# A two-layer graph kernel: the second convolution's products begin at row block 6, by halves of the first column

## The chip, the cores and the metric

One core of a Trainium2 chip (trn2). The metric is the device time of one execution in microseconds, and the median of the runs is what counts.

## The reference

The input is x (8192 x 128) and a dense adjacency matrix A (8192 x 8192, fp32, 256 MB). With `d = 1/sqrt(rowsum(M))`, `lap(M, x) = d * (M @ (d * x))`:

```python
z  = leaky_relu(lap(A, x) @ W1 + b1, 0.1)
d2 = |z_i|^2 + |z_j|^2 - 2 z @ z.T
S  = exp(-sqrt(max(d2, 0) + 1e-10) / 2), only the 4 largest of each row kept
out = layernorm(x + lap(S + A, x) @ W2 + b2)
```

So A is needed twice: for the first convolution, and again for the second one, whose row sums (and so its scaled input, here y2 = d2 * x) are known only once a row's four neighbours have been found.

## The kernel before

The rows are cut into 64 row blocks of 128 and into 8 groups ("supers") of 8 blocks, 1024 rows. A is read as 64 tiles of 1024 x 1024, each in two halves of 2 MB.

- First convolution, from 0 to about 1070 us: tiles are loaded, summed by VectorE and multiplied by TensorE; then z is computed and split in an upper and a lower part, since TensorE works in a reduced fp32 format and three passes of split parts restore the precision.
- Search, 64 row blocks: in `search` TensorE makes the scores of 128 rows against all 8192 (8 chunks into PSUM), ScalarE copies them to SBUF, VectorE finds the eight largest values (`top_values`, L955) and their places (`top_places`, L959). After every 8 blocks a chain of small steps of VectorE and ScalarE (`squared_distances` to `inverse_roots`) makes d2 of the group; GpSimd scales x with it (`scale_x`, L581), SP stores it to memory as y2 (`store_group`, L432) and loads the next x (`next_group`).
- Pieces: from row block LAG = 12 on, each block also carries one half tile of the second convolution. SP loads it in four quarters (`load_quarters`), ScalarE casts an upper part (`upper_piece`), GpSimd subtracts for the lower part (`lower_pieces`), TensorE multiplies after each pair of score chunks (`piece`, L1307). Half tile w stands in block w + LAG. Two halves make a product of one tile of A with one group of y2, which VectorE adds to `conv2_t` (`follow`, L970). `conv2_t` was cleared ahead (L567). The y2 group of a column is loaded from memory into `y2_now` and split into `y2_h` and `y2_l`. 52 blocks carry 26 of the 32 tiles of the first four columns.
- After the search: the 6 tiles left (LAGGED) in 24 units of 1 MB, four a tile, then 8 groups (one for each 1024 output rows) of 16 units, four tiles (j = 0 to 3) of the last four columns. Tiles j = 0 and 2, and all lagged tiles but the first two, are split in an upper and a lower part by ScalarE (`upper_unit`, L757) and VectorE (`lower_unit`, L1027); the others are multiplied in plain fp32. Units have six slots, so SP loads unit u (`load_unit`, L495) when unit u - 6 has been multiplied.
- Neighbours: once the last y2 group is stored, GpSimd gathers the four neighbours' y2 rows of each row, 32 indirect DMAs a group (L609), into two buffers. ScalarE weights them (`weight`, L769), VectorE adds the four (`pair_near` L1039, `sum_near` L1046), and TensorE turns the sum into the group's PSUM place (`turn`, L1372). Then VectorE adds everything (`totals`, L1056), TensorE applies W2 (`dense`, L1383), and a norm and a store follow.

All engines run orders written out by hand, with semaphores between them; within a group the unit k (0 to 15) sets where a step stands. Before the change ScalarE weights 8 rows at each of k = 4 to 7, VectorE sums at k = 9, TensorE turns at k = 11 (`GROUP_UNITS - 5`) and applies W2 for the group before at k = 1.

```python
LAG = PER + 4                        # 12; PER = 8, HALF = 4
BEHIND = (BLOCKS - LAG) // 2         # 26
LAGGED = EARLY * SUPERS - BEHIND     # 6
if u == 11:
    store_group(SUPERS - 1)
WEIGHT_AT = {k: 8 for k in range(UNITS_OF, 2 * UNITS_OF)}
```

## Time and profile before

| | us |
|---|---|
| median of 3 runs (lowest, highest) | 2795.06 (2793.22, 2796.98) |
| profiled execution, its own time | 2798.25 |
| its span, first to last instruction | 2796.4 |
| TensorE busy | 2568.3 (92%) |
| VectorE busy | 2307.3 (83%) |
| ScalarE busy | 1286.4 (46%) |
| GpSimd busy | 912.0 (33%) |
| DMA | 702.96 MB, 251 GB/s over the span |

Busy shares are means over stages with different limits, so they don't tell what a stage waits for. In rows of the timeline the first number is the start in us from the span's start, the second the duration, then the engine, the line, the operation, and output <- input with their shapes; what stands in brackets is the time that the engine was idle before, and what ended it. PE is TensorE, DVE VectorE, ACT ScalarE, POOL GpSimd, SPq SyncE's DMA queue.

### The profile page before, as it was taken

The page shows a single profiled execution, that of the slowest core. Times are in us where ns is not written, and L with a number is a line of the kernel's source. Part 1 is how long each engine was busy: PE and PEld are TensorE (multiplying, and loading weights), DVE is VectorE, ACT ScalarE, POOL GpSimd, SP SyncE. Part 2 cuts the span into 40 slices and gives each one's busy share as a digit, 9 for nine tenths or more (in the row PEclk, how much of TensorE's full clock was granted, in tenths as well). Part 3 has the DMA queues.
Part 4 walks back from the last instruction along what each step waited for, and adds up shares of the span by engine and source line. Part 5 has one row for each costly group of instructions (what it writes and reads, how often), then busy time and mean ns, then how long its engine had stood idle before and what let it go on. Part 6 is the DMA issues. An engine that isn't in the chain of part 4 may idle for free.

```text
span 2796.4 us, 25361 instructions
## 1 busy us (share of the span) xinstructions
PE 2568.3 (92%) x10010; PEld 1668.1 (60%) x10010; DVE 2307.3 (83%) x1039; ACT 1286.4 (46%) x1576; POOL 912.0 (33%) x711
## 2 busy tenths in 40 slices
PE   0578898899999998989999999999999997999998
PEld 0234343344678886556777777777777755666665
DVE  6878888888678877999999999999999975545555
ACT  0000000000466665446666767676767645444644
POOL 0000000000000000003555655555555638888860
PEclk9999999999999999999999999999999999999999
DMA  9899999998789981003343343434343489899996
GB/s 401 370 422 393 399 381 402 407 392 338 298 322 360 370 339 64 1 1 111 114 128 114 120 128 114 128 120 130 113 128 116 133 310 370 326 369 351 375 365 230
DMA packets 108408, 702.96 MB, mean 251 GB/s; under 512 B 14099, under 2 KB 28483, under 8 KB 65283
## 3 DMA queue, kind: packets, MB, share of 16 engines
q1 hardware_dynamic: 98786, 680.14, 64.2%
q0 software_dynamic: 9504, 21.22, 2.2%
q8 instruction: 79, 1.29, 0.2%
q14 instruction: 39, 0.31, 0.0%
HBM read 692.83 MB, written 8.47 MB: 251 GB/s over the span
## 4 chain that ended last, share of the span: by engine, by line
PE 52%; DVE 7%; POOL 4%; DMA 3%; ACT 1%; issue 1%; SPq 0%; ACTq 0%; DVEq 0%; POOLq 0%
PE score_ps L1262 23%; PE prod_ps L1307 10%; PE prod_ps L1322 9%; PE prod_ps L1214 6%; POOL gathered L609 4%; DVE top_at L959 3%; DVE top L955 3%; PE score_ps L1255 3%; DMA unit_raw<-adj_tiles 2%; PE score_ps L1383 1%; ACT unit_upper L757 0%; PE prod_ps L1372 0%; DMA y_rows<-x_y 0%; DMA ring<-adj_tiles 0%; ACT gathered L769 0%
## 5 line engine op out<-in xcount | busy, mean ns | idle before, releaser
L573 POOL TENSOR_TENSOR lower_quarters<-quarters,upper_piece 128x512 fp32r<-128x512 f32 x416 | 530.3, 1297 | 416.6 <-ACT upper_piece L697 416.6
L609 POOL DMA_INDIRECT gathered<-y_rows,top_at x256 | 341.9, 1336 | 92.6 <-issue 77.7
L1136 PE MATMUL prod_ps<-ring,y 128*128 128x512 f32 x672 | 309.6, 619 | 58.9 <-DMA ring<-adj_tiles 57.7
L724 ACT COPY scores_odd<-score_ps 128x1024 f32<-128x1024 f32 x256 | 259.4, 1016 | 209.5 <-PE score_ps L1262 190.5
L1262 PE MATMUL score_ps<-z_h 128*128 128x512 f32 x1024 | 353.8, 427 | 0.0
L724 ACT COPY scores_even<-score_ps 128x1024 f32<-128x1024 f32 x256 | 259.4, 1016 | 204.8 <-PE score_ps L1262 191.3
L1027 DVE TENSOR_TENSOR unit_lower<-unit_raw,unit_upper 128x2048 fp32r<-128x2048 f32 x80 | 182.2, 2290 | 199.3 <-ACT unit_upper L757 199.0
L812 DVE TENSOR_TENSOR half_sum<-ring 128x4096 f32<-128x4096 f32 x57 | 252.2, 4425 | 102.6 <-DMA ring<-adj_tiles 102.5
L1262 PE MATMUL score_ps<-z_l,z_h 128*128 128x512 f32 x1024 | 323.4, 397 | 0.0
L1262 PE MATMUL score_ps<-z_h,z_l 128*128 128x512 f32 x1024 | 317.8, 392 | 0.0
L955 DVE MAX8 top<-scores_odd 128x8 f32<-128x8192 f32 x32 | 278.1, 8691 | 28.1 <-ACT scores_odd L724 28.1
L955 DVE MAX8 top<-scores_even 128x8 f32<-128x8192 f32 x32 | 278.1, 8691 | 13.4 <-ACT scores_even L724 11.9
L959 DVE FIND_INDEX8 top_at<-top,scores_even 128x8 uint32<-128x8192 f32 x32 | 277.9, 8685 | 0.0
L959 DVE FIND_INDEX8 top_at<-top,scores_odd 128x8 uint32<-128x8192 f32 x32 | 277.9, 8684 | 0.0
L907 DVE TENSOR_TENSOR lower_ring<-ring,upper_ring 128x2048 fp32r<-128x2048 f32 x112 | 250.0, 2285 | 25.9 <-ACT upper_ring L653 25.8
L1136 PEld LDWEIGHTS prod_ps<-ring,y 128*128 128x128 f32 x672 | 131.5, 199 | 231.9 <-issue 186.8
L653 ACT CAST upper_ring<-ring 128x2048 fp32r<-128x2048 f32 x112 | 208.3, 1908 | 109.8 <-DMA ring<-adj_tiles 54.0
L627 ACT COPY conv_t<-prod_ps 128x1024 f32<-128x1024 f32 x28 | 28.4, 1012 | 484.3 <-PE prod_ps L1136 484.3
L557 POOL DMA_DIRECT2D d_row<-d_rows x1 | 0.6, 556 | 727.5 <-DVE d_rows L915 727.5
L697 ACT CAST upper_piece<-quarters 128x512 fp32r<-128x512 f32 x416 | 237.5, 622 | 0.0
L757 ACT CAST unit_upper<-unit_raw 128x2048 fp32r<-128x2048 f32 x80 | 150.7, 1902 | 170.4 <-DMA unit_raw<-adj_tiles 170.3
L1322 PE MATMUL prod_ps<-unit_raw,y_late 128*128 128x512 f32 x512 | 222.5, 592 | 0.0
(139 smaller groups left out, 3872.1 us busy)
## 6 DMA issues: line engine op xcount, KB each, us to landing
ring<-adj_tiles SPq DMA_DIRECT2D x170, 2048.0 KB, 9.7
unit_raw<-adj_tiles SPq DMA_DIRECT2D x152, 1024.0 KB, 7.6
quarters<-adj_tiles SPq DMA_DIRECT2D x208, 512.0 KB, 4.0
park<-adj_tiles SPq DMA_DIRECT2D x14, 2048.0 KB, 9.7
x_y<-x_part SPq DMA_DIRECT2D x12, 512.0 KB, 3.8
y<-x_part SPq DMA_DIRECT2D x8, 512.0 KB, 10.6
work<-d_row POOLq DMA_DIRECT2D x8, 512.0 KB, 7.8
y_rows<-x_y SPq DMA_DIRECT2D x8, 512.0 KB, 5.4
```

The costliest lines, as they stand in the source:

```text
L573: nc.gpsimd.tensor_tensor(lower_quarters[:, b, at_c], quarters[:, b, at_c], upper_pieces[i % UP][:, :].bitcast(fp32), ALU.subtract).then_i ...
L609: nc.gpsimd.indirect_dma_start(gathered[g % 2][:, k, b * F:(b + 1) * F], None, y2_rows, bass.IndirectOffsetOnAxis(ap=near[:, g * PER + b, ...
L697: nc.scalar.copy(upper_pieces[i % UP][:, :], quarters[:, i // PB, i % PB * PCOLS:(i % PB + 1) * PCOLS]).then_inc(s_upiece, 1)
L724: nc.scalar.copy(scores[t % 2][:, c * SB:(c + 1) * SB], score_ps[:, c % 2 * SB:(c % 2 + 1) * SB]).then_inc(s_evac, 1)
L812: nc.vector.tensor_tensor(half_sum[:, :], tile_half(n, 0), tile_half(n, 1), ALU.add).then_inc(s_summed, 1)
L907: nc.vector.tensor_tensor(lower_slot(v, q * 2 * SB, 2 * SB), whole_slot(v, q * 2 * SB, 2 * SB), upper_slot(v, q * 2 * SB, 2 * SB).bitcast( ...
L955: nc.vector.max(top[:, t, :], scores[t % 2][:, :]).then_inc(s_top, 1)
L959: nc.vector.max_index(top_at[:, t, :], top[:, t, :], scores[t % 2][:, :]).then_inc(s_at, 1)
L1136: last = nc.tensor.matmul(place(c * BANK), stationary(b), moving(b * SB + c * BANK), start=start and b == 0, stop=stop and b == HALF - 1)
L1262: last = nc.tensor.matmul(score_ps[:, n % 4 * BANK:(n % 4 + 1) * BANK], still[:, t * P:(t + 1) * P], moving[:, n * BANK:(n + 1) * BANK], s ...
L1307: last = nc.tensor.matmul(prod_ps[:, at_ps + at_c:at_ps + at_c + BANK], still[:, h, b * F:(b + 1) * F], moving[:, at_c:at_c + BANK], start ...
L1322: ins = nc.tensor.matmul(prod_ps[:, at_ps:at_ps + BANK], still[:, (k * 2 + b) * F:(k * 2 + b + 1) * F], moving[:, b * SB + c * BANK:b * SB ...
```

## The change

Pieces begin at row block 6 (LAG = HALF + 2), so 58 blocks carry 29 tiles, and three tiles (12 units) are left for after the search in place of six. For this:

- The chain that makes d2 is cut in nine parts instead of eight (`CHAINS`): rows 0 to 3 of group 0, rows 4 to 7, and then groups 1 to 7. The first is finished by VectorE inside block 3, with ScalarE's roots and exponential in block 4 and ahead of block 5.
- The first column is taken by halves: half tiles w = 0 to 7 are the first halves of all eight row tiles, w = 8 to 15 the second halves. Each of these is a product of its own. The first eight are copied to `conv2_t` by ScalarE (`first_product`) at the head of block w + 7, so that it isn't cleared beforehand; the other eight are added by VectorE, as all later ones.
- The y2 of groups 0 and 1 is split straight from `x_y2`, the buffer in which it was made, and only groups 2 and 3 go through `y2_now`. SP's loop is written out, with `store_group` and `next_group` two half tiles apart.
- After the search the store of the last y2 group stands at unit 9 instead of 11, the loads of late y2 at 7 and 11 instead of 9 and 13.
- In groups 0 and 1 the weights stand at k = 12 to 15 and the sums and the turn at k = 15; later groups keep k = 4 to 7, 9 and 11. The dense product of the group before stands at k = 2 instead of 1.

```diff
-    LAG = PER + 4
+    LAG = HALF + 2
...
+    CHAINS = [(0, HALF), (HALF, PER)] + [(g * PER, (g + 1) * PER) for g in range(1, SUPERS)]
+
+    def piece_tile(w):
+        return (w % SUPERS, 0, w // SUPERS) if w < PERIOD else (w // 2 % SUPERS, w // PERIOD, w % 2)
+
+    def piece_product(w):
+        return w if w < PERIOD else PERIOD + (w - PERIOD) // 2
...
-    WEIGHT_AT = {k: 8 for k in range(UNITS_OF, 2 * UNITS_OF)}
...
+    def weights_at(g):
+        return GROUP_UNITS - UNITS_OF if g < 2 else UNITS_OF
+
+    def near_at(g):
+        return GROUP_UNITS - 1 if g < 2 else 2 * UNITS_OF + 1
+
+    def turn_at(g):
+        return GROUP_UNITS - 1 if g < 2 else 3 * UNITS_OF - 1
...
             for u in range(RAW_SLOTS, len(UNITS)):
+                if u == 7:
+                    load_late(EARLY, SUPERS - 1)
                 if u == 9:
-                    load_late(EARLY, SUPERS - 1)
+                    store_group(SUPERS - 1)
                 if u == 11:
-                    store_group(SUPERS - 1)
-                if u == 13:
                     sp.wait_ge(s_y2st, 16 * SUPERS)
                     load_late(SUPERS - 1, SUPERS)
-                if u == 15:
+                if u == 12:
                     load_x(0)
                     load_x(1)
...
-            pool.wait_ge(s_prod_half, 2 * PROD2)
-            nc.gpsimd.memset(conv2_t[:, :], 0.0).then_inc(s_zeroed, 1)
...
+            def first_product(w):
+                ii = piece_tile(w)[0]
+                m = piece_product(w) + PROD2
+                act.wait_ge(s_piece, (w + 1) * PIECES)
+                act.wait_ge(s_added, m)
+                nc.scalar.copy(conv2_t[:, ii * SB:(ii + 1) * SB], prod_ps[:, m % 2 * SB:(m % 2 + 1) * SB]).then_inc(s_added, 1)
...
             for t in range(BLOCKS):
+                if t == HALF + 1:
+                    degree_root(0)
+                if 0 <= t - LAG - 1 < SUPERS:
+                    first_product(t - LAG - 1)
...
+                if t == HALF - 1:
+                    dve.wait_ge(s_at, t + 1)
+                    keep_similarities(0)
+                    degrees(0)
+                    inverse_roots(0)
...
-                if g >= 0 and k == GROUP_UNITS - 5:
+                if g >= 0 and k == turn_at(g):
                     turn(g)
-                if g >= 1 and k == 1:
+                if g >= 1 and k == 2:
                     dense(g - 1, 0, PER)
```

Three places of the order show the moves that the prediction speaks of. The first is ScalarE at the head of a row block with pieces; `scores` rows are the copies of two chunks. Before:

```order
L724 COPY scores_odd<-score_ps 128x1024 x2
L697 CAST upper_piece_119<-quarters 128x512
L697 CAST upper_piece_120<-quarters 128x512
L724 COPY scores_odd<-score_ps 128x1024 x2
L697 CAST upper_piece_117<-quarters 128x512
L697 CAST upper_piece_118<-quarters 128x512
L724 COPY scores_even<-score_ps 128x1024 x2
L697 CAST upper_piece_119<-quarters 128x512
L697 CAST upper_piece_120<-quarters 128x512
```

In the change, at the first such place:

```order
L745 COPY scores_even<-score_ps 128x1024 x2
L703 CAST upper_piece_117<-quarters 128x512
L703 CAST upper_piece_118<-quarters 128x512
L735 COPY conv_t<-prod_ps 128x1024
L745 COPY scores_odd<-score_ps 128x1024 x2
L703 CAST upper_piece_119<-quarters 128x512
L703 CAST upper_piece_120<-quarters 128x512
L745 COPY scores_odd<-score_ps 128x1024 x2
L703 CAST upper_piece_117<-quarters 128x512
L703 CAST upper_piece_118<-quarters 128x512
```

One copy of a product (`conv_t<-prod_ps`) stands between the casts of the block before and the first copies of scores of the next.

The second is SP after the search, from the load of unit 9 (before) and of unit 6 (in the change) on; `y_rows<-x_y` is the store of the last y2 group, `y_late` the loads of late y2. Before:

```order
L499 DMA y_late<-y_rows 128x24x128
L495 DMA unit_raw_102<-adj_tiles 128x2048
L495 DMA unit_raw_103<-adj_tiles 128x2048
L432 DMA y_rows<-x_y_88 128x8x128
L495 DMA unit_raw_104<-adj_tiles 128x2048
L495 DMA unit_raw_99<-adj_tiles 128x2048
L499 DMA y_late<-y_rows 128x8x128
L495 DMA unit_raw_100<-adj_tiles 128x2048
L495 DMA unit_raw_101<-adj_tiles 128x2048
L505 DMA y_stage<-x_part 128x1024
```

In the change:

```order
L500 DMA unit_raw_99<-adj_tiles 128x2048
L504 DMA y_late<-y_rows 128x24x128
L500 DMA unit_raw_100<-adj_tiles 128x2048
L500 DMA unit_raw_101<-adj_tiles 128x2048
L456 DMA y_rows<-x_y_88 128x8x128
L500 DMA unit_raw_102<-adj_tiles 128x2048
L500 DMA unit_raw_103<-adj_tiles 128x2048
L504 DMA y_late<-y_rows 128x8x128
L500 DMA unit_raw_104<-adj_tiles 128x2048
L510 DMA y_stage<-x_part 128x1024
L510 DMA x_y_88<-x_part 128x1024
```

The store moved from between units 10 and 11 to between units 8 and 9, and the wait for it, with the second load of late y2, from between 12 and 13 to between 10 and 11.

The third is ScalarE in group 0: casts of split units, and the weights (`gathered`). Before:

```order
L757 CAST unit_upper_111<-unit_raw_99 128x2048
L757 CAST unit_upper_112<-unit_raw_100 128x2048
L757 CAST unit_upper_113<-unit_raw_101 128x2048
L757 CAST unit_upper_114<-unit_raw_102 128x2048
L769 ACTIVATE gathered_97<-gathered_97,top 128x128 x32
L757 CAST unit_upper_111<-unit_raw_101 128x2048
L757 CAST unit_upper_112<-unit_raw_102 128x2048
L757 CAST unit_upper_113<-unit_raw_103 128x2048
L757 CAST unit_upper_114<-unit_raw_104 128x2048
L757 CAST unit_upper_111<-unit_raw_103 128x2048
```

In the change:

```order
L787 CAST unit_upper_111<-unit_raw_101 128x2048
L787 CAST unit_upper_112<-unit_raw_102 128x2048
L787 CAST unit_upper_113<-unit_raw_103 128x2048
L787 CAST unit_upper_114<-unit_raw_104 128x2048
L799 ACTIVATE gathered_97<-gathered_97,top 128x128 x32
L787 CAST unit_upper_111<-unit_raw_103 128x2048
L787 CAST unit_upper_112<-unit_raw_104 128x2048
L787 CAST unit_upper_113<-unit_raw_99 128x2048
L787 CAST unit_upper_114<-unit_raw_100 128x2048
```

The weights of group 0 stood between the casts of tile j = 0 and those of j = 2; now they stand behind those of j = 2, ahead of the casts of group 1.

## Rows read from the trace of the kernel before

**Rows 1.** Windows by stage: length, each engine's busy us and count, granted clock, DMA.
```profile
1306.40:2256.20 949.80, 949.80 (x4490) 693.36 (x4488) 918.65 (x215) 646.71 (x853) 538.67 (x420) 1.00 0.39 121
2256.20:2338.00 81.80, 73.28 (x255) 46.87 (x254) 64.26 (x34) 38.39 (x25) 41.57 (x20) 1.00 1.02 396
...
2363.70:2376.00 12.30, 0.03 (x1) 0.03 (x1) 0.05 (x1) 11.32 (x34) 9.25 (x11) 0.59 0.63 236
2376.00:2405.10 29.10, 28.68 (x97) 18.29 (x98) 20.33 (x10) 12.51 (x7) 24.23 (x17) 0.94 0.75 273
2405.10:2732.70 327.60, 320.11 (x1151) 203.15 (x1151) 170.73 (x233) 161.97 (x294) 247.93 (x196) 0.99 0.96 365
...
2285.70:2338.00 52.30, 45.65 (x191) 34.87 (x190) 41.55 (x22) 33.26 (x19) 39.68 (x19) 1.00 1.02 399
```

**Rows 2.** Timeline of VectorE in the search: searches of blocks 0, 11, 13, 63, one addition.
```profile
1096.72 8.70 DVE L955 MAX8 top<-scores_even 128x8 f32<-128x8192 f32 x1 [10.47 <-ACT scores_even L724]
...
1288.37 8.68 DVE L955 MAX8 top<-scores_odd 128x8 f32<-128x8192 f32 x1
...
1325.06 8.70 DVE L955 MAX8 top<-scores_odd 128x8 f32<-128x8192 f32 x1 [1.12 <-ACT scores_odd L724]
1333.67 1.20 DVE L970 TENSOR_TENSOR conv_t<-conv_t,prod_ps 128x1024 f32<-128x1024 f32 x1
...
2256.17 8.69 DVE L955 MAX8 top<-scores_odd 128x8 f32<-128x8192 f32 x1 [1.12 <-ACT scores_odd L724]
```

**Rows 3.** Timeline of ScalarE: the head of block 14, and the last table load.
```profile
1324.92 1.14 ACT L697 CAST upper_piece<-quarters 128x512 fp32r<-128x512 f32 x2
1327.34 1.02 ACT L724 COPY scores_even<-score_ps 128x1024 f32<-128x1024 f32 x1 [1.27 <-PE score_ps L1262]
...
2268.12 1.28 ACT L714 ACT_TABLE_LOAD   x1
```

**Rows 4.** Timelines of SP and GpSimd at the last y2 store; the page's DMA issues.
```profile
2281.56 0.43 SPq L432 DMA_DIRECT2D y_rows<-x_y  x1
...
2292.83 2.82 POOL L609 DMA_INDIRECT gathered<-y_rows,top_at  x1 [14.93 <-DMA y_rows<-x_y]
...
y_rows<-x_y SPq DMA_DIRECT2D x8, 512.0 KB, 5.4
```

**Rows 5.** Windows of 32 gathers each, columns as in rows 1 (GpSimd only gathers).
```profile
2292.80:2360.30 67.50, 62.15 (x245) 45.38 (x244) 48.12 (x25) 34.30 (x19) 57.76 (x32) 1.00 1.02 404
2360.30:2411.40 51.10, 38.37 (x133) 24.67 (x132) 23.81 (x12) 24.25 (x40) 41.36 (x32) 0.87 0.75 273
2411.40:2458.70 47.30, 45.87 (x163) 27.76 (x162) 22.93 (x36) 23.65 (x47) 37.67 (x32) 1.00 0.98 370
sum 165.90, PE 146.39 PEld 97.81 DVE 94.86 ACT 82.20 POOL 136.79; mean PE 48.80 PEld 32.60 DVE 31.62 ACT 27.40 POOL 45.60
```

**Rows 6.** Line views: all gathers, what GpSimd waited for, subtractions from 2292.8 to 2458.7.
```profile
L609 POOL DMA_INDIRECT gathered<-y_rows,top_at x256: 940/944/3033, 2292.8 to 2711.5; - x128
...
  issue: 77.7, 255
...
L1027 DVE TENSOR_TENSOR unit_lower<-unit_raw,unit_upper x32: 2281/2291/2340, 2292.5 to 2455.5; 128x2048 fp32r<-128x2048 f32 x32
```

**Rows 7.** Timelines in group 0: its last gather, the weights, TensorE's next split product, the sums.
```profile
2359.10 0.94 POOL L609 DMA_INDIRECT gathered<-y_rows,top_at  x1 [0.30 <-issue]
...
2364.68 9.45 ACT L769 ACTIVATE gathered<-gathered,top 128x128 f32<-128x128 f32 x32 [20.26 <-DMA gathered<-y_rows,top_at]
...
2375.97 2.08 PE L1322 MATMUL prod_ps<-unit_upper,y_late_h 128*128 128x512 f32 x4 [12.31 <-ACT unit_upper L757]
...
2380.36 2.29 DVE L1039 TENSOR_TENSOR gathered<-gathered 128x2048 f32<-128x2048 f32 x1
2382.68 1.23 DVE L1046 TENSOR_TENSOR near_sum<-gathered 128x1024 f32<-128x1024 f32 x1
```

**Rows 8.** Timelines in group 2: first half of the weights, TensorE at tile j = 2.
```profile
2464.02 4.79 ACT L769 ACTIVATE gathered<-gathered,top 128x128 f32<-128x128 f32 x16
...
2486.52 1.48 PE L1322 MATMUL prod_ps<-unit_upper,y_late_h 128*128 128x512 f32 x4
```

More of the change, by code:

```diff
@@ L64, in resnorm_graph_kernel @@
     Y2_SPLIT_NO = {j: n for n, (u, j) in enumerate(sorted(Y2_SPLIT_AT.items()))}
-    WEIGHT_AT = {k: 8 for k in range(UNITS_OF, 2 * UNITS_OF)}
-    WEIGHED = {k: sum(WEIGHT_AT.get(i, 0) for i in range(k)) for k in range(GROUP_UNITS + 1)}
+    WEIGHTS = PER * K // UNITS_OF
+    def weights_at(g):
[4 more added lines that the diff above has]
+        return GROUP_UNITS - 1 if g < 2 else 3 * UNITS_OF - 1
     def parts(g):
@@ L481, in _ @@
-            gg = EARLY - 1
-            load_quarters(gg * PERIOD + 1, gg, 1)
-            store_group(2 * gg)
-            next_group(2 * gg + 1)
-            with sp.Fori(gg * SUPERS + 1, BEHIND) as q:
-                for h in range(2):
-                    load_quarters(q * 2 + h, gg, h)
+            for w in range(2 * BEHIND):
+                g = w // PER - 1
+                if g >= 0 and w % PER == 0:
+                    store_group(g)
+                if g >= 0 and w % PER == 2:
+                    next_group(g + 1)
+                load_quarters(w)
+                gg = (w + 1) // PERIOD
+                if gg >= 2 and w % PERIOD == PERIOD - 1:
+                    load_y2(gg, 0)
+                if gg >= 2 and w % PERIOD == 0:
+                    load_y2(gg, 1)
@@ L988, in degrees, with positive_distances @@
-            def degrees(g):
-                dve.wait_ge(s_deg, g * 3 + 1)
-                nc.vector.tensor_tensor(small[:, 0, :], small[:, 3, :], row_sum[:, g * PER:(g + 1) * PER],
+            def positive_distances(n):
+                first, last = CHAINS[n]
+                dve.wait_ge(s_dist, n * 2 + 1)
+                nc.vector.tensor_scalar(dist[:, 0, 0:last - first], dist[:, 0, 0:last - first], 0.0, EPS_DIST,
+                                        ALU.max, ALU.add).then_inc(s_dist, 1)
@@ new lines, in keep_similarities, with degrees @@
+            def keep_similarities(n):
+                first, last = CHAINS[n]
+                dve.wait_ge(s_exp, n * 2 + 2)
+                nc.vector.tensor_reduce(small[:, 3, 0:last - first], dist[:, 1, 0:last - first], X, ALU.add).then_inc(s_deg, 1)
+                nc.vector.tensor_copy(sim[:, first:last, :], dist[:, 1, 0:last - first])
+            def degrees(n):
+                first, last = CHAINS[n]
+                dve.wait_ge(s_deg, n * 3 + 1)
+                nc.vector.tensor_tensor(small[:, 0, 0:last - first], small[:, 3, 0:last - first], row_sum[:, first:last],
@@ L1105, in _ @@
                 if u % UNITS_OF == UNITS_OF - 1 and UNITS_OF <= u < LAG_UNITS + UNITS_OF:
-                    follow(u // UNITS_OF - 1 + BEHIND + LAG // 2)
-                if g >= 0 and k == 9:
+                    i = u // UNITS_OF - 1
+                    dve.wait_ge(s_udone, (i + 1) * UNITS_OF)
+                    follow(BESIDE + i, UNITS[i * UNITS_OF][1])
+                if g >= 0 and k == near_at(g):
                     pair_near(g)
@@ L1342, in raw_unit @@
                     still = y2_late[:, (gg - EARLY) * SB:(gg - EARLY + 1) * SB]
-                return unit_pass(u, still, unit_raw[u % RAW_SLOTS], first, k == UNITS_OF - 1 and (q < LAGGED or gg == SUPERS - 1),
+                return unit_pass(u, still, unit_raw[u % RAW_SLOTS], first, k == UNITS_OF - 1 and (q < LAGGED or gg == SUPERS - 1 and turn_at(ii) < GROUP_UNITS - 1),
                                  chunks)
```

223 lines of the change are left out of this document (107 added, 116 removed).

## The prediction

> **What bounds the kernel now.** I read the windows by stage first, then the chain of waits, then the timelines of the engines at the two seams that the change touches. The reader is to see three stretches. In the search (to 2256.2) TensorE is busy all the time and VectorE nearly so [rows 1, 2]: without product pieces a row block takes VectorE's 17.42 us (from 1096.72 to 1288.37, 11 blocks), with pieces TensorE's 18.62 us (from 1325.06 to 2256.17, 50 blocks). After it, up to 2338.0, 24 lagged products run beside transfers that fill all queues (396 GB/s) [rows 1]. Then eight groups of 16 products follow, 54.6 us each when nothing is amiss (327.6 us for six), at a DMA share of 0.96 [rows 1].
>
> Beside these groups GpSimd gathers near rows, 32 gathers for a group, without a pause: 255 of the 256 wait only for issue, 0.305 us each [rows 6]. TensorE waits for them once: in group 0 ScalarE stands 20.26 us before the weights, the casts queue behind it, and TensorE idles 12.31 us [rows 7]. By group 2 the weights start without a wait [rows 8]. So before the change gathers are early by a little from group 2 on, and whatever shortens the lagged stretch uses up this lead.
>
> I count from A, the start of the last top-eight search, 2256.17. The end is A + 540.2.
>
> **Search.** Pieces begin at block 6 in place of 12, so six blocks go from 17.42 to 18.62 us: 6 x 1.20 = +7.2 us [rows 2]. The similarities of rows 0 to 3 are now finished inside block 3, where VectorE sets the pace. It waits there for a root of ScalarE behind a table load of 1.28 us [rows 3]; with the small operations, and what they cost elsewhere subtracted, I take 2.3 us, between 0 (hidden) and 5. Search: **+9.5**, so A becomes 2265.7.
>
> The eight copies of ScalarE stand at the head of a block, where it idles 1.27 us [rows 3]; a copy of this size takes 1.02 there, so the cover holds by 0.25 us. If it failed, 8 x 1.02 = 8 us. The second eight products bring a 1.20 us addition in each block, not in every second: 17.42 + 1.20 = 18.62, just TensorE's pace, and VectorE has 1.12 us idle in the other blocks before and after to absorb small operations [rows 2]. So nothing, at most 2 us. Clearing the sum held up nobody: zero. On SP the stores and loads of the y2 groups now stand two tiles apart, so that the load does not block behind its store; TensorE never waited there, so zero too. The reading of y2 from x's own buffer for the first two columns takes out two loads that nobody waited for.
>
> **The gathers' start.** GpSimd's first gather needs the last y2 group in memory. GpSimd is idle for 14.93 us before it, so the scaling of that group ended at 2277.90; but SP issues the store at 2281.56, since it stands behind the load that waits for the fifth lagged product, and the first gather starts at 2292.83, A + 36.7 [rows 4]. In the change the store is two loads earlier, behind the third product, so the scaling sets it: 3.7 us sooner. The landing took some 10 us behind queued loads, where such stores usually take 5.4 [rows 4]; fewer are queued now. So 3.7 to 8.7 us sooner, and I take 6.2: A + 30.5.
>
> **Their pace.** The median gather takes 0.944 us, the least 0.940, and 0.305 of issue come ahead of it [rows 6]. The first 96 would need 90.6 + 28.9 = 119.5 us, but took 165.9, while VectorE was busy 94.86 us [rows 5, 6]. That is 46.4 us more, or 0.49 us for each us of VectorE; single gathers take up to 3.03 [rows 6]. By the Trainium skill, page "SBUF — State Buffer", section "SBUF: two separate sides", the port pair that VectorE and GpSimd share is an exclusive lock, and a DMA from GpSimd waits for its descriptors until a VectorE operation that holds it is over. Taken for all of VectorE's work this would make the factor 1 and the 96 gathers of before 214 us; the trace has 165.9, so it disagrees in size, and what it would make of the change is the last rival.
>
> In that stretch 32 subtractions ran [rows 6], 14 of them for lagged products. The change leaves two of those and lets two more of group 2 in: ten fewer of 2.29 us. Four additions of lagged products (1.20, [rows 2]) and two splits of late y2 of the same width also leave it. VectorE: 94.86 - 22.9 - 7.2 = 64.8 us, the excess 31.7, the 96 gathers 151.2 us. They end at A + 181.7.
>
> **The lagged stretch and the groups.** Lagged products go from six tiles to three: 12 of the 16 split units leave. The 16 took from 2285.7 to 2338.0 [rows 1], 3.27 us each, so TensorE would begin group 0 at A + 81.8 - 39.2 = A + 42.6. In groups 0 and 1 the weights now come after the last cast of the group, and the turn of the near sums after its last product, so the stall of 12.3 us at the third tile of group 0 goes: group 0 takes 67.1 - 12.3 = 54.8 [rows 1, 7]. What is late next is the turn itself. The first 32 gathers meet some ten subtractions and two additions (25.3 us of VectorE), take 39.9 + 12.4 us and end near A + 83; landing and weights take until A + 97 (4.6 and 9.45), the two sums until A + 101 (2.29 and 1.23) [rows 7]; TensorE is there at A + 97.4. A wait of about 4 us, and group 1 about even.
>
> In group 2 the weights stand early again, after the raw tile's start, and its third tile's casts queue behind them. TensorE would be at this tile at A + 42.6 + 54.8 + 54.6 + 26.8 = A + 178.8. From the end of a group's last gather to TensorE's next split product took 2375.97 - 2360.04 = 15.9 us [rows 7]. So the third tile starts at A + 181.7 + 15.9 = **A + 197.6**, which swallows the earlier 4 us and is a wait of up to 19. From there on GpSimd needs about 50 us a group against 54.6, so it does not decide again. From this tile to the end took 2796.4 - 2486.52 = 309.9 us [rows 8], with loads at 0.96 of the queues, so I leave it. The end: A + 507.5.
>
> The dense product, one unit later, may take part of TensorE's short waits for the totals away; but the loads set the pace of these groups, so I count nothing, and up to 6 us in the range. A wait also lowers the granted clock: 0.59 in the stall and 0.94 in the 29.1 us after it [rows 1], worth 1.7 us; two such waits in place of one go into the range.
>
> **Sum.** 2265.7 + 507.5 = 2773.2 against a span of 2796.4: **-23.2 us**. The profiled execution took 2798.25 (1.85 around its span), so it would be 2775; the median of the runs, 2795.06, lies 0.11% under it, so the forecast is **2772**. Bounds on the terms: search +7 to +14, start of the gathers 3.7 to 8.7 sooner, factor 0.41 to 0.59 (6 us either way): 2764 to 2781 for this case.
>
> **Rivals.**
>
> *The loads set it, not the gathers.* If gathers run faster than I think (VectorE idles while TensorE waits), the end is what the queues allow: 12 loads of 1.05 MB at 396 GB/s are 31.8 us, and the idle share in the two stretches around the old stall (12.3 x 0.37 and 29.1 x 0.25) gives 11.9 more [rows 1]: A + 496.5, **2761**. For it: 0.96 of the queues in use. Against: it needs 140 us for 96 gathers. Chance 0.17.
>
> *The gathers keep their old pace.* 165.9 us again for 96, because the same subtractions are packed tighter: 14.7 us later, **2787**. Chance 0.14.
>
> *The first y2 half comes a block late.* If the chain in block 3 is not through when TensorE reaches block 6, all later blocks move by 17.4 us: **2789**, no change. Against: ScalarE's part stands in blocks 4 and 5, behind copies that run ahead of VectorE. Chance 0.05.
>
> *Slower: gathers stand still whenever VectorE works.* With a factor of 1 the 96 gathers take 119.5 + 64.8 = 184.3 us, the third tile of group 2 starts at A + 230.7, and the end is A + 540.6: the tail gains nothing and the search has cost 9.5, so **2805**. It decides from a factor of 0.84 on (A + 530.7 at the end). The packing after a short lagged stretch speaks for more contention, 0.49 in rows 5 against it. Chance 0.04.
>
> *The change does not do what it says*, and the products only move about: 2795, chance 0.02. Against it, the order of the instructions has 12 loads fewer after the search.
>
> **How the numbers follow.** The forecast has 0.58. A measurement here can tell about 0.2% (5.6 us) from no change, so faster means under 2789.5: 0.58 + 0.17 + 0.14 = 0.89; same 0.07; slower 0.04. The range of 2758 to 2787 takes in the loads' case with 3 us for the dense product and the old pace, and leaves out the last three.
>
> **What would show it.** Right: the last top-eight search starts near 2266; the store of the last y2 group is issued within 1 us of its scaling; the first gather at A + 30, the 96th ends at A + 176 to A + 188; a wait of ScalarE for gathers in groups 0 and 2, and TensorE's longest idle time in group 2 before the third tile, 8 to 19 us; none after. Wrong: no such wait (the loads' case), or blocks longer than 18.7 us between 6 and 21, or a first gather later than A + 36.

## The result and the profile after

The changed kernel takes 2784.85 us (median of 8 runs, 2779.89 to 2790.22), the kernel before 2794.32 in the same comparison (8 runs): ratio 0.9962, 95% interval 0.9948 to 0.9975. The forecast was 2772, in a range of 2758 to 2787: faster, as said, but by 9.5 us and not by 23. The profiled execution took 2784.44 us around a span of 2782.6, against 2796.4 before.

I go through the changed kernel's trace as the prediction did, with A again the start of the last top-eight search. VectorE's timeline gives the search (the first number is the start in us, the second the length):

```profile
1148.29 8.68 DVE L986 MAX8 top<-scores_odd 128x8 f32<-128x8192 f32 x1
1166.82 8.66 DVE L986 MAX8 top<-scores_even 128x8 f32<-128x8192 f32 x1
...
1201.58 8.68 DVE L986 MAX8 top<-scores_even 128x8 f32<-128x8192 f32 x1
1218.98 8.67 DVE L986 MAX8 top<-scores_odd 128x8 f32<-128x8192 f32 x1
1237.25 8.70 DVE L986 MAX8 top<-scores_even 128x8 f32<-128x8192 f32 x1 [0.73 <-ACT scores_even L745]
...
2260.98 8.70 DVE L986 MAX8 top<-scores_odd 128x8 f32<-128x8192 f32 x1 [1.12 <-ACT scores_odd L745]
```

A is 2260.98, 4.8 later than before [rows 2], where 9.5 were forecast. Block 3, with the chain in it, took 18.53 us: 1.13 more than VectorE's pace and not 2.3. Of the blocks with pieces, block 6 (1201.58 to 1218.98) still ran at VectorE's 17.40 and block 7 at 18.27; only then is the pace 18.61. I take it that TensorE had a lead to use up.

What stands behind the search, by windows (length, busy time and instructions of each engine, granted clock, DMA share, GB/s); the cuts are the first late product, the turns of groups 0 and 2, and TensorE's start at the third tile of group 2:

```profile
2261.02:2310.09 49.07, 40.73 (x110) 21.22 (x109) 33.17 (x19) 14.71 (x12) 17.02 (x11) 0.96 1.02 386
2310.09:2369.05 58.96, 51.87 (x164) 31.87 (x165) 22.98 (x12) 26.43 (x42) 48.22 (x36) 0.93 0.98 382
...
2453.00:2464.97 11.97, 0.01 (x2) 0.01 (x1) 0.39 (x3) 11.39 (x35) 8.92 (x11) 0.65 0.55 194
2464.97:2481.08 16.11, 15.01 (x49) 11.32 (x50) 12.39 (x6) 8.43 (x11) 13.39 (x9) 0.73 0.44 151
2481.08:2756.64 275.56, 268.47 (x961) 167.60 (x960) 145.42 (x196) 137.52 (x245) 172.45 (x139) 1.00 0.97 359
```

The gathers, that is GpSimd's timeline at the first and at the 96th, and a window of the 96 (columns as above):

```profile
2292.00 2.76 POOL L615 DMA_INDIRECT gathered<-y_rows,top_at  x1 [9.28 <-DMA y_rows<-x_y]
...
2448.47 0.94 POOL L615 DMA_INDIRECT gathered<-y_rows,top_at  x1 [0.30 <-issue]
```

```profile
2292.00:2449.41 157.41, 144.42 (x504) 94.19 (x503) 77.54 (x86) 65.38 (x96) 128.45 (x96) 0.95 0.93 359
```

And the timelines where TensorE waits: the turn of group 0, the third tile of group 2 (with ScalarE ahead of it), and the end of a later group:

```profile
2369.05 3.78 PE L1412 MATMUL prod_ps<-ident,near_sum 128*128 128x128 f32 x16 [7.10 <-DVE near_sum L1083]
...
2453.58 4.78 ACT L799 ACTIVATE gathered<-gathered,top 128x128 f32<-128x128 f32 x16 [22.29 <-DMA gathered<-y_rows,top_at]
...
2463.03 1.88 ACT L787 CAST unit_upper<-unit_raw 128x2048 fp32r<-128x2048 f32 x1
2464.82 3.18 ACT L811 ACTIVATE row_out<-row_out,stat 128x128 f32<-128x128 f32 x8
...
2464.97 2.08 PE L1362 MATMUL prod_ps<-unit_upper,y_late_h 128*128 128x512 f32 x4 [11.96 <-ACT unit_upper L787]
...
2469.84 2.08 PE L1362 MATMUL prod_ps<-unit_upper,y_late_h 128*128 128x512 f32 x4 [1.10 <-ACT unit_upper L787]
...
2532.95 1.20 PE L1362 MATMUL prod_ps<-unit_lower,y_late_h 128*128 128x512 f32 x4 [0.45 <-DVE unit_lower L1064]
2535.15 1.19 PE L1362 MATMUL prod_ps<-unit_lower,y_late_h 128*128 128x512 f32 x4 [1.00 <-DVE unit_lower L1064]
```

The reader is to see that the chain is the one forecast, with other lengths. The first gather starts at A + 31.0 (forecast A + 30.5). The 96th ends at A + 188.4 (A + 181.7). TensorE waits 11.96 us at the third tile of group 2, which starts at A + 204.0 (A + 197.6): the wait of group 0 [rows 7] has moved there. TensorE began group 0 at A + 49.1 and not at A + 42.6, which this wait hid. From the tile to the end it takes 317.6 us and not 309.9: the turn of group 2 comes 16.11 us after the tile's start, at a granted clock of 0.73, and the later groups take 55.1 us each, with two waits of TensorE for VectorE's subtractions at the end of the third tile. Before the change such a group waited for the totals instead, and seven took 54.4 on the mean (the turns of groups 0 and 7 are 381.1 apart).

### The profile page after: what moved, and what is told of

It is laid out like the page before. It is cut to its first block, busy times and chain, and to the rows that moved or that the text cites. A ratio compares the mean times of both kernels' runs of the same rounds, so it can differ in the third digit from the quotient of the medians.

```text
span 2782.6 us, 25191 instructions
## 1 busy us (share of the span) xinstructions
PE 2562.6 (92%) x10010; PEld 1673.2 (60%) x10010; DVE 2281.6 (82%) x1033; ACT 1299.5 (47%) x1625; POOL 950.6 (34%) x759
## 4 chain that ended last, share of the span: by engine, by line
PE 52%; DVE 6%; POOL 5%; ACT 3%; issue 2%; DMA 1%; ACTq 0%; DVEq 0%; POOLq 0%
PE score_ps L1301 25%; PE prod_ps L1347 11%; PE prod_ps L1253 6%; PE prod_ps L1362 5%; POOL gathered L615 5%; PE score_ps L1294 3%; DVE top_at L990 2%; DVE top L986 2%; ACT gathered L799 1%; DVE unit_lower L1064 1%; ACT unit_upper L787 1%; ACT row_out L811 1%; DVE row_out L1109 0%; DVE gathered L1076 0%; PE score_ps L1424 0%
## 5 line engine op out<-in xcount | busy, mean ns | idle before, releaser
L576 POOL TENSOR_TENSOR lower_quarters<-quarters,upper_piece 128x512 fp32r<-128x512 f32 x464 | 591.5, 1297 | 468.8 <-ACT upper_piece L703 468.8
L1175 PE MATMUL prod_ps<-ring,y 128*128 128x512 f32 x672 | 313.6, 626 | 54.6 <-DMA ring<-adj_tiles 54.6
L615 POOL DMA_INDIRECT gathered<-y_rows,top_at x256 | 325.9, 1273 | 87.0 <-issue 77.7
L1064 DVE TENSOR_TENSOR unit_lower<-unit_raw,unit_upper 128x2048 fp32r<-128x2048 f32 x68 | 155.0, 2292 | 145.4 <-ACT unit_upper L787 145.4
L703 ACT CAST upper_piece<-quarters 128x512 fp32r<-128x512 f32 x464 | 264.9, 622 | 0.0
L1301 PEld LDWEIGHTS score_ps<-z_h,z_l 128*128 128x128 f32 x1024 | 192.8, 188 | 46.8
```

The lines of the kernel that those rows point to most:

```text
L576: nc.gpsimd.tensor_tensor(lower_quarters[:, b, at_c], quarters[:, b, at_c], upper_pieces[i % UP][:, :].bitcast(fp32), ALU.subtract).then_i ...
L615: nc.gpsimd.indirect_dma_start(gathered[g % 2][:, k, b * F:(b + 1) * F], None, y2_rows, bass.IndirectOffsetOnAxis(ap=near[:, g * PER + b, ...
L703: nc.scalar.copy(upper_pieces[i % UP][:, :], quarters[:, i // PB, i % PB * PCOLS:(i % PB + 1) * PCOLS]).then_inc(s_upiece, 1)
L1175: last = nc.tensor.matmul(place(c * BANK), stationary(b), moving(b * SB + c * BANK), start=start and b == 0, stop=stop and b == HALF - 1)
L1301: last = nc.tensor.matmul(score_ps[:, n % 4 * BANK:(n % 4 + 1) * BANK], still[:, t * P:(t + 1) * P], moving[:, n * BANK:(n + 1) * BANK], s ...
```

## The experiments

My theory after this: the train of gathers sets the end, and its length is 119.5 us for 96 plus some half a microsecond for each microsecond of VectorE's work beside it. Rivals: the loads set it, or the number of lagged tiles on TensorE does. Whole times vary by several us, and a good part of that is the first convolution: the first top-eight search began anywhere from 1090.9 to 1105.1 in the 17 traces, and no edit touches what is ahead of it. So I give the median, the ratio of the runs to those of the kernel before on the same chip (not always that of the two medians), and from the trace the end counted from A. A trace is one execution.

### The dense product one unit earlier

```diff
-                if g >= 1 and k == 2:
+                if g >= 1 and k == 1:
                     dense(g - 1, 0, PER)
```

> The changed kernel with its dense products back at the second unit of the next group (one unit earlier), nothing else. Chain theory: with the dense product one unit later, VectorE's row statistics, ScalarE's root, the second half of the weights and the casts behind them all come about 2 us later, and TensorE waits for VectorE's subtractions in the second split tile of groups 3 to 7 (55.1 us a group). One unit earlier these waits go and the short waits for the totals come back: 54.4 us a group, about 3 us less, 2782, with the distance of the near-sum turns of groups 3 to 7 falling from 55.1 to 54.4. Rival (the loads set the pace of these groups, the place of the dense product does not matter): 2785 and 55.1 as before.

Measured: 2780.51, ratio 0.9955 (0.994 to 0.997), the end at A + 516.9 in place of A + 521.6. The turns of groups 3 to 7 are 53.0 to 54.9 apart, and TensorE waits for the totals (1.1 to 1.7 us) in place of the subtractions. From the end of the 96th gather to the end of the kernel it takes 327.6 us; with the dense product later it is 333.2 in the changed kernel, and 333.6 to 334.7 in the four other variants below that keep it and wait in group 2. So the place costs about 6 us. With six lagged tiles it is likewise: 333.6 us with the later place (the beginning at block 12, below), 325.9 with the earlier one (late weights in two groups of the kernel before, below). The medians alone, 4 us apart with overlapping intervals, would not show it.

### Late weights in groups 0 to 6, with the dense product at either place

```diff
     def weights_at(g):
-        return GROUP_UNITS - UNITS_OF if g < 2 else UNITS_OF
+        return GROUP_UNITS - UNITS_OF if g < SUPERS - 1 else UNITS_OF
```

(the same in near_at and turn_at)

> The changed kernel with the weights after the last cast, and the near sums and their turn at the end of the group, in groups 0 to 6 and not only in 0 and 1. Gather theory: the 96th gather set the third tile of group 2 (12.0 us of wait, then 4.8 us of slow restart). With late weights nothing is queued behind the gathers there: both go, 16 to 17 us, and the casts of groups 3 to 6 no longer stand behind weights, so a group falls from 55.1 to 53 to 54.4 us, 3 to 10 us more. 2758 to 2766. Rival (the loads set the end, the wait only let the queues run ahead): the 12 us of wait come back as waits for loads, DMA share 0.98 or more throughout, 2775 or more.

> Late weights in groups 0 to 6 and the dense product one unit earlier. Chain theory: with no weights between the root and the casts, the earlier dense product has nothing to give, and its waits for the totals (0.5 to 2 us a group) come back: 0 to 6 us more than with late weights alone. Rival (the place of the dense product does not matter): the same within 1 us.

Measured: 2773.59, ratio 0.9921 (0.9903 to 0.9939), the end at A + 505.6; with the dense product earlier 2776.38, 0.9934 (0.9919 to 0.9949), A + 515.9. With late weights the turns of groups 2 to 6 are 52.84 apart, TensorE busy throughout, at a DMA share of 0.99 (the row is a window of gathers 97 to 256, columns as above; the second a timeline):

```profile
2447.90:2707.70 259.80, 259.80 (x951) 166.84 (x950) 143.34 (x193) 135.40 (x241) 211.28 (x160) 1.00 0.99 379
```

```profile
2724.10 2.07 PE L1362 MATMUL prod_ps<-unit_upper,y_late_h 128*128 128x512 f32 x4 [7.48 <-ACT unit_upper L787]
```

So the loads did not set 54.6 or 55.1 us a group: TensorE runs at 52.84 beside them. And the wait for gathers has moved on to the only group with early weights, the last. With the dense product earlier the waits for totals come back, 0.6 to 1.7 us in each of six groups. But the end hangs on the last gather in both (below), and it ended 10.3 us later there, so the waits need not be the reason for the later end; the intervals of the two ratios overlap, and which place is better here is not shown.

### A beginning at block 8 and at block 12

```diff
-    LAG = HALF + 2
+    LAG = HALF + 4
```

(PER + 4 for block 12; both store y2 group 6 behind the last pieces' loads, and the second scales group 6 there)

> The second convolution begins at row block 8 in place of 6, so one tile more lags (four units of 3.3 us after the search) and two blocks more keep VectorE's pace. Gather theory: the search is 2 us shorter, the gathers run beside four more subtractions and an addition (10.4 us x 0.49 = 5 us longer), and TensorE's 13 us more come out of its wait for the near rows: 2783 to 2788, and the wait at the third tile of group 2 falls to about 3 to 5 us. Rival (the lagged products set the end): 13.1 - 2 = 11 us more, 2796.

> The changed kernel with the second convolution beginning at row block 12 as in the kernel before (six lagged tiles); the late weights of groups 0 and 1, the later dense product and the sooner store stay. Gather theory: the search is 5 us shorter; TensorE begins group 0 near A + 82, loses nothing there, and reaches the third tile of group 2 near A + 218, when the 96th gather (A + 198 to A + 202) no longer makes it wait: the end at A + 526 to A + 531, 2785 to 2789, so that the earlier beginning itself is worth 0 to 4 us of the 9.5. Rival (the lagged tiles on TensorE are what the change gains): 3 tiles x 13.1 us less 5 us of search = 34 us slower, 2819.

Measured: block 8 2789.39, a little over the 2783 to 2788 expected, ratio 0.9983 (0.9973 to 0.9993), A + 528.9. The 96th gather ends at A + 195.1, 6.7 later, with 88.7 us of VectorE beside the 96. The wait at the third tile of group 2 did not fall to 3 to 5 us, as I expected, but rose to 15.83: the wait at the turn of group 0 fell instead, from 7.10 to 2.40, and the gathers moved more than TensorE did. Block 12: 2811.09, 1.0048 (1.0032 to 1.0065), A + 552.5, far over the range that I had given the gather theory. This run is no clean measure of the beginning: y2's lagged rows were loaded behind the added store, so that TensorE idled 11.76 us at the first lagged product, and the first gather came at A + 40.3. What it still shows is the train: 110.2 us of VectorE, 178.5 us for 96 gathers, and 333.6 us from there to the end.

### VectorE's subtractions taken away

```diff
                 nc.scalar.copy(unit_upper[n % UPPER_SLOTS][:, :], unit_raw[u % RAW_SLOTS][:, :]).then_inc(s_uup, 1)
+                if u < BY_ACT:
+                    nc.scalar.copy(unit_lower[u % RAW_SLOTS][:, :], unit_raw[u % RAW_SLOTS][:, :]).then_inc(s_ulow, 1)
...
-                if u in SPLIT_NO:
+                if u in SPLIT_NO and u >= BY_ACT:
                     lower_unit(u)
```

> The changed kernel with the 24 subtractions of the lagged tile, of groups 0 and 1 and of the first tile of group 2 taken from VectorE: ScalarE copies the raw unit in their place, so the low-order part of these products is left out (a second full copy is multiplied). Contention theory: the gathers lose 0.49 us for each us of VectorE; 77.5 - 54.6 = 22.9 us of VectorE are left beside the first 96, which then take 119.5 + 11.2 = 131 us in place of 157.4, and the wait at the third tile of group 2 goes, the end 10 to 20 us sooner unless ScalarE (46 us more) becomes late. Rival (the gathers are slow because the loads fill the queues): 150 to 158 us as before.

Measured: 2763.14 (ratio 0.9889, 0.9871 to 0.9906), the end at A + 499.9. This kernel leaves out the low-order part of these products, so it is a measurement and not a candidate. The window of the 96 gathers, and their line in the view by lines (count, busy us and mean ns, what the engine waited for):

```profile
2288.97:2410.90 121.93, 114.59 (x393) 72.97 (x392) 15.30 (x34) 95.60 (x114) 92.98 (x96) 0.97 1.00 378
```

```profile
L617 POOL DMA_INDIRECT gathered<-y_rows,top_at x96 | 93.0, 969 | 39.0 <-issue 29.0 <-DMA y_rows<-x_y 10.0
```

At a DMA share of 1.00 the gathers run near their least, 969 ns on the mean, 122 us for 96 where 131 were expected. So it is VectorE that slows them, not the loads. 62.2 us of VectorE fewer took 35.5 us off the train, 0.57 each, while the 15.3 us that were left added only 2.4. The first 96 gathers of seven traces:

| kernel | VectorE busy, us | length, us | excess over 119.5 for each us of VectorE |
|---|---|---|---|
| before | 94.7 | 165.7 | 0.49 |
| changed | 77.5 | 157.4 | 0.49 |
| late weights in groups 0 to 6 | 78.7 | 154.8 | 0.45 |
| beginning at block 8 | 88.7 | 162.9 | 0.49 |
| late weights on the kernel before (below) | 105.6 | 175.0 | 0.53 |
| beginning at block 12 | 110.2 | 178.5 | 0.54 |
| without the subtractions | 15.3 | 121.9 | 0.16 |

The ten other traces lie between 0.46 and 0.51.

The half is a mean, and single gathers show what it is made of. Here are one subtraction of VectorE in the changed kernel, and two gathers of GpSimd, one that began before it and one that began while it ran:

```profile
2392.91 2.29 DVE L1064 TENSOR_TENSOR unit_lower<-unit_raw,unit_upper 128x2048 fp32r<-128x2048 f32 x1 [1.95 <-ACT unit_upper L787]
```

```profile
2392.54 0.94 POOL L615 DMA_INDIRECT gathered<-y_rows,top_at  x1 [0.30 <-issue]
2393.79 2.23 POOL L615 DMA_INDIRECT gathered<-y_rows,top_at  x1 [0.30 <-issue]
```

The first took its 0.94 us. The second ended at 2396.02, 0.82 us after the subtraction. Of the 96 gathers in this trace 26 took longer than 1.0 us, one for each of the 24 subtractions and the two sums of neighbour pairs, and each of them ended 0.81 to 0.90 us after the operation in which it began; together they lost 37.8 us, the whole excess over 119.5. In the kernel before it was 34 gathers for 32 subtractions and two sums. The row statistics lengthened no gather in any trace. So a gather waits for such an operation to end if it begins while it runs, which costs 1.3 to 1.6 us each on the mean of the traces with all subtractions, and the number of such operations counts, not VectorE's busy time.

By the Trainium skill, page "SBUF — State Buffer", section "SBUF: two separate sides", the port pair that VectorE and GpSimd share is an exclusive lock, and a DMA from GpSimd waits for its descriptors while a VectorE operation holds it. The trace agrees with such a wait: 2.23 us in place of 0.94, to 0.82 us after the subtraction's end. It disagreed in size in the prediction because I took it for all of VectorE's work, and not for the operation that runs when a gather begins. That the port pair is the reason, no run here shows.

### The last y2 group scaled and stored sooner

```diff
+                if t == BLOCKS - 1:
+                    sum_similarities(SUPERS)
+                    degrees(SUPERS)
+                    inverse_roots(SUPERS)
                 top_places(t)
```

> The changed kernel, but in the last row block VectorE finishes the inverse degree roots before its index search and not after it, so that the last y2 group is scaled and stored sooner. Gather theory: the scaling ends 5.7 us sooner, the first gather starts near A + 25.3 (A is the start of the last top-eight search) in place of A + 31.0, the 96th ends 5 to 6 us sooner, and so does the kernel: the end at A + 516 in place of A + 521.6, median about 2779. Rival (the loads set the end): the wait at the third tile of group 2 shrinks, the end stays at A + 521 to 522, 2785.

> Late weights in groups 0 to 6 together with the earlier scaling. Gather theory: what is left of waits for gathers there, 6.7 us at the turn of group 0 and 7.5 us at the third tile of group 7, both shrink by 5 to 6 us, but only the second counts for the end as long as gathers run without a pause: A + 500 in place of A + 505.6, median 2768. Rival (TensorE alone sets the pace, 52.84 us a group, and the gathers are paced by it): A + 505, 2773.

> The changed kernel with the earlier scaling, and the store of the last y2 group issued by ScalarE's queue and not by SP's (SP stood at A + 9.4 to A + 20.3 in the issue of one load, so the earlier scaling alone, which ended at A + 15.7, moved the first gather by nothing). The store goes out at A + 16 and lands 5 to 9 us later; the index search ends at A + 22.4. Gather theory: first gather at A + 22.5 to A + 26 in place of A + 31, the 96th and the end 5 to 8 us sooner: 2777 to 2780. Rival (loads set the end): 2785.

> The same store with late weights in groups 0 to 6. Gather theory: of the wait at the third tile of group 7 (7.5 to 10.6 us) 5 to 8 go, and the end with it: A + 497 to A + 500 in place of A + 505.6, about 2766. Rival (the gathers give back the lead, since more of them run beside VectorE's work): A + 505, 2772.

Measured: scaling alone 2788.32, ratio 0.9963 (0.9947 to 0.9978), first gather A + 31.7, no gain where 2779 was expected. Its timelines of GpSimd and SP say why:

```profile
2276.17 10.43 SPq L500 DMA_DIRECT2D unit_raw<-adj_tiles  x1
...
2280.64 1.90 POOL L586 TENSOR_TENSOR x_y<-x_y,d 128x1024 f32<-128x1024 f32 x1 [15.38 <-DVE d L1033]
...
2287.12 0.43 SPq L456 DMA_DIRECT2D y_rows<-x_y  x1
...
2298.49 2.77 POOL L615 DMA_INDIRECT gathered<-y_rows,top_at  x1 [15.96 <-DMA y_rows<-x_y]
```

The scaling ended 6 us sooner, at 2282.54, but SP stood 10.43 us in the issue of one load, so that the store went out 4.6 us after the scaling, and the first gather came 11 us after that. With the store on ScalarE's queue the first gather started at A + 26.7, 4.3 us sooner than in the changed kernel, and in that trace the end came 4.8 us sooner, at A + 516.9. But this was the fastest of the seven executions; the median is 2788.33, where 2777 to 2780 were expected, and the ratio of 0.9958 (0.9942 to 0.9973) shows no gain over the changed kernel's 0.9962. With late weights neither helped as expected: 2772.05 (0.9908, 0.9891 to 0.9925), A + 508.9, and 2771.03 (0.9899, 0.988 to 0.9918), A + 514.0; in the second the first gather came 15.7 us after the store's issue, at A + 31.5 after all. So a sooner store is not yet a sooner start; that a sooner start carries through to the end is seen in one trace, and not in the medians.

### The parts one by one

The late weights on the kernel before, in two groups and in seven (there with the dense product later), and the changed kernel without them. The edits are the functions weights_at, near_at and turn_at of the change put into the kernel before, and for the changed kernel

```diff
-        return GROUP_UNITS - UNITS_OF if g < 2 else UNITS_OF
+        return GROUP_UNITS - UNITS_OF if g < 0 else UNITS_OF
```

> The kernel before with one part of the change alone: weights, near sums and turn at the end of groups 0 and 1. The second convolution still begins at row block 12. Gather theory: the 12.3 us of wait in group 0 and its slow restart go, TensorE reaches the third tile of group 2 near A + 216, the 96th gather there comes at A + 202 to A + 206, so a wait of 2 to 6 us is left: the end 8 to 12 us sooner, 2782 to 2786, all that the whole change gains. Rival (the gain comes from the three lagged tiles fewer): 2790 to 2794.

> The kernel before with late weights in groups 0 to 6 and the dense product one unit later, the beginning still at row block 12. Gather theory: nothing waits for gathers any more, TensorE sets the pace (52.84 us a group) from A + 82 on: the turn of group 0 near A + 135, the end near A + 522, 2776, some 3 us more than with the earlier beginning (2773.6), where TensorE then waits for gathers. Rival (lagged tiles on TensorE count in full): 34 us more than that, 2808.

> The changed kernel with early weights in all groups (units 4 to 7 of each), so that the earlier beginning stands without the late weights. Gather theory: TensorE then waits some 20 us at the third tile of group 0 (32 gathers end near A + 81, sooner than A + 89.5 since VectorE idles with TensorE), the 96th gather comes near A + 182, and group 2 no longer waits: the third tile of group 2 near A + 207 against A + 204, the end at A + 520 to A + 524, 2783 to 2788, so the late weights in two groups are worth nothing here either. Rival (late weights are worth the wait of group 0): 12 to 20 us more than the changed kernel, 2797 to 2805.

Measured: the late weights of two groups alone 2797.39, ratio 0.9991 (0.9979 to 1.0004), no gain: my expectation missed. The wait of 12.31 us in group 0 went and came back in group 2, here in TensorE's timeline:

```profile
2480.85 2.08 PE L1332 MATMUL prod_ps<-unit_upper,y_late_h 128*128 128x512 f32 x4 [12.36 <-ACT unit_upper L765]
```

The 96th gather ended at A + 211.8, not at A + 202 to 206: while TensorE waits, VectorE has nothing to subtract and the gathers run fast; without the wait two more subtractions fell beside them, and 36 gathers that had to wait lost 1.54 us each where 34 had lost 1.36. The changed kernel without late weights takes 2786.45, 0.9965 (0.9951 to 0.9978), the same as with them. It waits in group 0, as expected, and no more in group 2:

```profile
2360.18 2.07 PE L1362 MATMUL prod_ps<-unit_upper,y_late_h 128*128 128x512 f32 x4 [21.42 <-ACT unit_upper L787]
```

So the late weights of two groups are worth nothing on either side, and the change's gain comes from the rest of it; I take this to be the earlier beginning, with its sooner store. Late weights in seven groups on the kernel before: 2787.99, 0.9956 (0.9941 to 0.9971), A + 531.4, as much as the whole change; 2776 was expected, but a wait of 11.37 us stands at the third tile of group 7, where I had none.

### The last group too

In group 7 the weights go behind the casts of the third tile, and its turn between the two halves of the last tile; the second kernel adds the sooner scaling and ScalarE's store.

```diff
     def weights_at(g):
-        return GROUP_UNITS - UNITS_OF if g < SUPERS - 1 else UNITS_OF
+        return GROUP_UNITS - UNITS_OF if g < SUPERS - 1 else 2 * UNITS_OF
...
                     elif u == len(UNITS) - 1:
                         part.then_inc(s_half_done, 1)
+                        turn(SUPERS - 1)
```

> Late weights in groups 0 to 6, and in group 7 the weights behind the casts of its third tile, its turn between the two column halves of its last tile. Gather theory: the last wait for gathers (7.5 us at the third tile of group 7, with 3 us of slow restart) goes but for 1 to 3 us: the end at A + 497 to A + 499, about 2766. Rival (what is late next is the near sum at the turn of group 7): no gain, 2773.

> The same with the earlier scaling and the last y2 store issued by ScalarE's queue. Gather theory: with no wait for gathers left in group 7, only the wait at the turn of group 0 (6.7 us) is left to shorten, by the time that the store lands sooner (0 to 5 us, since the landing took 10.9 and 15.7 us behind queued loads in the two runs): 0 to 5 us less than e_late8. Rival (nothing waits for gathers any more): the same.

Measured: 2767.43 (ratio 0.9898, 0.9879 to 0.9917), and 2763.78 (0.9865, 0.9844 to 0.9885), the fastest whole computation of the study: by the ratios 1.0% less than the changed kernel. In the traces the ends are A + 506.0 and A + 500.5; a wait of 9.90 and 7.08 us for gathers is left at the third tile of group 7, more than expected. In all these versions the end hangs on the last gather: it comes 58.1 to 59.4 us after the 256th in the five with late weights in groups 0 to 6 (A + 447.1 and A + 505.6 in the first), and 51.9 and 50.8 us after it in these two. The first of the two gained some 7 us there, but its gathers ended 7 us later than those of late weights in groups 0 to 6, which no edit explains: its trace gains nothing, its median 6 us. Of the sooner store's 3.7 us in the median little is shown by the first gather, at A + 30.7 for A + 31.8.

## Why the prediction was off

The path was right: the gathers decide, the wait of group 0 comes back at the third tile of group 2, and nothing waits for gathers later. Its sizes were not. From the forecast span of 2773.2 to the measured 2782.6:

- **Search, +9.5 forecast, +4.8 measured: 4.7 us less.** The chain of block 3 cost 1.13 and not 2.3. Blocks 6 to 11 cost 4.7 and not 7.2 (110.1 us after 105.4): blocks 6 and 7 were still faster than TensorE's pace, and before the change these six already took 0.9 more than six times 17.42. The start of the search, 0.6 earlier, and some 0.4 in other blocks I put down to chance. The eight copies of ScalarE cost nothing, as said: from block 8 on the pace is 18.61, with them and behind them.
- **The gathers' start**, A + 31.0 for A + 30.5: right, with the store issued at once after its scaling, but partly by luck. I had misread why the store was late before: the fifth lagged product was done 5.5 us ahead of it, and what held it was SP, which stood 8.45 us in the issue of a load (the line below this list, the first of its two loads). In the changed kernel SP stood again, 10.37 us, and was free at A + 20.4, 1.3 us before the scaling ended.
- **The gathers' pace, the first step that failed: 6.2 us more.** The step is "VectorE: 94.86 - 22.9 - 7.2 = 64.8 us, the excess 31.7"; VectorE measured 77.5, the excess 37.9. 24 subtractions fell beside the gathers, not 22, since four of the lagged tiles were left and not two. I had also taken off four additions where three left, and let the row statistics and totals of one more group, some 7 us, stay outside the window. With 77.5 the formula gives 157.5, and the trace has 157.4, but by the single gathers that is luck: the statistics lengthen none. Of the 6.2 us, two more waits at the 1.36 us of before make 2.7, and 26 waits of 1.45 in place of 1.36 make 2.4; why they were longer is not shown.
- **The start of group 0.** TensorE was there at A + 49.1, not A + 42.6: the four split units left took 18.4 us, not 13.1. It waited for the gathers anyway, so this cost nothing, and the wait was 11.96 us where my figures make some 15.
- **"From this tile to the end took 309.9 us, so I leave it", the second that failed: 7.7 us more.** 4.8 lie between the tile's start and the turn (16.11 for 11.29 us): after a wait of 12 us TensorE ran at 0.73 granted clock, and the casts came one by one behind weights and normalizing. In the kernel before this stretch followed no wait. The rest, 2.9, is what the turn of group 2 to the end took more (301.5 for 298.6). The later dense product, for which I counted nothing, or a gain, costs 6.3 there by the run with it undone, which takes 295.3; why that is 3.3 less than in the kernel before, with the dense product at the same place, stays open.
- **The pace of the groups was not the loads'.** I left 54.6 us a group to the queues; with late weights TensorE does 52.84 beside them. The rival in which the loads decide falls with it. The old pace of the gathers (165.9 us for 96) and a stand-still beside all of VectorE's work (184.3) fall with the 157.4, and the late first half of y2 with block 6, which waits for nothing.
- **The profiled execution.** I took the median to lie 3 us under it; after the change it lies on it.

SP's timeline in the kernel before, ahead of the last y2 store [rows 4]:

```profile
2272.59 8.92 SPq L495 DMA_DIRECT2D unit_raw<-adj_tiles  x2
```

2772 + 3 - 4.7 + 6.4 + 7.7 = 2784.4 (6.4 is 6.2 with the start and the casts behind it); the median is 2784.85. The tail gained 18.6 us from A and not 32.7.

What the runs add is where this gain comes from. The removal of the visible wait in group 0, the longest idle stretch of TensorE behind the search, is worth nothing in itself; the gain comes from the train of gathers, which ends 14.0 us sooner (the 96th at A + 188.4 for A + 202.4), 5.6 of it by its start and 8.3 by its length, with 24 subtractions beside it and not 32: ten of lagged tiles left, and two of group 2 came in. The search takes 4.8 back, the dense product some of the rest. Not tried was the earlier beginning with the dense product and the store left at their old places.

## What to carry to other kernels

When a stream beside the main work (here gathers) ends a wait, shortening the wait moves it to the next place that needs the stream; ask what shortens the stream itself, and count the operations that hold it up in the whole new window, also those that move in. Look at single items of the stream beside the other engine's operations: a mean loss for each us of busy time hides which of them cost anything. Compare the distance from the last item of the stream to the end over variants: where it is constant, the stream sets the time. A small step moved by one unit should be followed through every engine's queue; here a dense product that ran 1.4 us later made casts and subtractions as much later on two other engines.

## What was unexpected of the hardware

- SP's issue of a raw-unit load takes 0.33 us on the median, but once in each of the 17 traces it took 8.4 to 10.5 us: always for the load right behind that of late y2. In the kernel with the sooner scaling this held the store back by 4.6 us. What it waited for, the traces don't show.
- From the issue of the same 512 KB store to the first gather it took 9.3 us in the changed kernel and 11.4 with the sooner scaling, both from SP, and 10.9, 14.9 and 15.7 in the three traces with the store on ScalarE's queue: another queue to issue from did not make it land quicker.
- A gather that begins while a subtraction runs ends 0.8 to 0.9 us after it; one that began 0.4 us before it took its usual 0.94 us.
